# The squared lengths of q and k: turned on TensorE, squared on ScalarE and summed on VectorE, in place of two-column products

**Profile.** One profiled execution on the slowest core, in us unless ns is written; L12 is line 12 of the kernel. 1 busy time (PEld: TensorE's weight loads), 2 busy tenths in 40 slices (PEclk: granted clock), 3 DMA queues, 4 the chain that ended last, 5 costly groups with the idle time before them and its releaser, 6 DMA issues. The chain is left out here.

```text
span 1810.8 us, 41166 instructions
## 1 busy us (share of the span) xinstructions
PE 1562.3 (86%) x17619; PEld 1299.9 (72%) x17620; DVE 1124.3 (62%) x1681; ACT 858.2 (47%) x1072; POOL 820.3 (45%) x947
## 2 busy tenths in 40 slices
PE   7589999999999998488999999999999999975834
PEld 6457777777777776367887888788888878864712
DVE  6557777777777752644656656565665657434397
ACT  4324555455455541544565546555554655423135
POOL 0147768876877750544524343454424444301000
PEclk9869999999999998688898988999888899976956
DMA  5232122212222100111111110111111021101010
GB/s 215 55 56 46 37 49 52 46 37 55 46 46 43 37 2 1 55 27 40 36 28 37 39 33 16 40 36 38 31 34 37 13 51 19 46 7 48 17 45 24
DMA packets 202993, 73.36 MB, mean 41 GB/s; under 512 B 184188, under 2 KB 193468, under 8 KB 201532
## 3 DMA queue, kind: packets, MB, share of 16 engines
q1 hardware_dynamic: 202812, 70.74, 16.8%
HBM read 43.18 MB, written 8.39 MB: 28 GB/s over the span
## 5 line engine op out<-in xcount | busy, mean ns | idle before, releaser
L893 DVE TENSOR_REDUCE a_chunk_max<-a_ps_r 128x1 f32<-128x402 f32 x512 | 287.4, 575 | 124.3 <-PE a_ps_r L712 113.6
L850 ACT ACTIVATE a_probs<-a_ps_s 128x1024 f32<-128x1024 f32 (+1 forms) x208 | 213.2, 1025 | 260.1 <-PE a_ps_s L740 250.4
L1903 DVE SCALAR_TENSOR_TENSOR d_conv<-d_pj,d_tap_cols,d_conv 128x504 f32<-128x504 f32 x336 | 245.3, 733 | 64.7 <-ACT d_conv L1701 56.6
L657 POOL TENSOR_TENSOR a_probs_lo<-a_probs 128x1024 bf16<-128x1024 f32 x128 | 241.0, 1892 | 69.1 <-ACT a_probs L850 68.7
L712 PE MATMUL a_ps_r<-a_k_both,a_q_twice 128*128 128x402 f32 x512 | 205.0, 407 | 30.1 <-DVE a_chunk_max L893 18.8
L739 PE MATMUL a_ps_s<-a_q_twice,a_k_both 128*128 128x512 f32 (+1 forms) x416 | 176.8, 425 | 0.0
L740 PE MATMUL a_ps_s<-a_q_max,a_k_hi 72*128 72x512 f32 (+1 forms) x416 | 165.3, 397 | 0.0
L756 PE MATMUL a_ps_acc<-a_v_hi,a_probs 128*128 128x65 bf16 (+1 forms) x1664 | 152.4, 195 | 0.2
L757 PE MATMUL a_ps_acc<-a_v_lo,a_probs 128*128 128x64 bf16 (+1 forms) x1664 | 150.2, 194 | 0.0
L712 PEld LDWEIGHTS a_ps_r<-a_k_both,a_q_twice 128*128 128x128 f32 x512 | 100.1, 196 | 65.5 <-DVE a_chunk_max L893 31.9
L1701 ACT ACTIVATE d_conv<-d_pj,d_tap_cols 128x512 f32<-128x512 f32 x112 | 76.5, 683 | 116.7 <-PE d_pj L1384 116.5
(11 more groups left out here) (358 smaller groups left out, 3946.5 us busy)
## 6 DMA issues: line engine op xcount, KB each, us to landing
f_wts<-in_L_xattn_packed_dram SPq DMA_DIRECT2D x8, 1056.0 KB, 14.2
a_q_twice<-q_split SPq DMA_DIRECT2D x32, 256.0 KB, 5.9
a_k_hi<-a_k_both SPq DMA_DIRECT2D x16, 400.2 KB, 3.9
a_kv<-in_ctx_dram SPq DMA_DIRECT2D x16, 384.0 KB
a_q_max<-q_split SPq DMA_DIRECT2D x16, 256.0 KB, 3.4
d_raw_qk<-in_L_attn_qk_dram SPq DMA_DIRECT2D x16, 256.0 KB, 2.7
inv_back<-d_inv_both SPq DMA_DIRECT2D x16, 256.0 KB, 2.0
d_x_both<-inv_back SPq DMA_DIRECT2D x128, 32.0 KB, 2.4
```

Of the source, the lines that this page charges most:

```text
L657: nc.gpsimd.tensor_tensor(probs_lo[0:w, g % LO_RING, :], probs[0:w, g % RING, :], upper[0:w, g % RING, :], ALU.subtract).then_inc(s["lo_po ...
L850: nc.scalar.activation(probs[0:width(k), g % RING, :], ps_s[g % 2][0:width(k), :], ACT.Exp).then_inc(s["exp_done"], 1)
L893: nc.vector.tensor_reduce(chunk_max[:, rows, c:c + 1], bank[:, 0:MC], AX_X, ALU.max).then_inc(freed[u % 2], 1)
L1903: ins = nc.vector.scalar_tensor_tensor(out=dst, in0=src[:, :, 0:T - d], scalar=taps[:, col, TAPS - 1 - d:TAPS - d], in1=dst, op0=ALU.mult, ...
```

**Timings so far.**

| what | before |
|---|---|
| time, median of 3 | 1817.28 us |
| time of the profiled execution | 1812.67 us |
| its span | 1810.8 us |
| TensorE products, busy | 1562.3 us (86%) |
| TensorE weight loads, busy | 1299.9 us (72%) |
| VectorE, busy | 1124.3 us (62%) |
| ScalarE, busy | 858.2 us (47%) |
| GpSimd, busy | 820.3 us (45%) |
| mean granted TensorE clock | 0.899 of 2.4 GHz |

**Computes.**

```python
B, T, D = (16, 64, 256); H, DK, DV = (32, 48, 96)     # as the kernel runs it
q = silu(short_conv(h @ Wq, conv_q_w)).reshape(b, t, H, DK)
k = silu(short_conv(h @ Wk, conv_k_w)).reshape(b, t, H, DK)
v = silu(short_conv(h @ Wv, conv_v_w)).reshape(b, t, H, DV)
l2norm = lambda x: x * rsqrt(sum(x * x, axis=-1, keepdims=True) + 1e-6)
q, k = l2norm(q), l2norm(k)
g = -exp(A_log) * softplus(h @ Wa + dt_bias); beta = sigmoid(h @ Wb)
# per token, for every head
S = S * exp(g); delta = (v - k @ S) * beta; S = S + outer(k, delta); o = (q * DK ** -0.5) @ S
o = rmsnorm(o, gnorm_w) * silu(h @ Wg)
```

**Change tried.** The unsquared `kq` is turned by TensorE, 128 tokens at a time, so that tokens lie on the partitions; four turned blocks fill one bank of `PJ`, and a pair needs four such banks (q in two halves, k in two halves). ScalarE squares each bank into `sq` or `sk`. VectorE sums the 64 columns of each head, adds the small constant, and makes `mult` and `q_eps` as before. `head_sel` is gone. Banks that hold turned blocks are freed by the square, all other banks by VectorE as before. On ScalarE q's squares now stand behind k's Silu, and in the start of the stage the exponential of pair 1 stands behind its squares.

```diff
             for p in range(2):
                 both("q", p)
                 both("k", p)
-                uses.append(("len", p))
+                uses.extend([("sq", p, k) for k in range(4)])
...
                 if even and quad >= 1:
                     uses.append(("out", quad - 1, 2))
                 if far:
-                    uses.append(("len", i + 2))
+                    uses.extend([("sq", i + 2, 0), ("sq", i + 2, 1)])
                 if even and quad >= 1:
                     uses.append(("out", quad - 1, 3))
+                if far:
+                    uses.extend([("sq", i + 2, 2), ("sq", i + 2, 3)])
...
+        def freed(eng, count):
+
+            if count > 0:
+                last = order[count - 1]
+                mine = [u for u in order[:count] if (u[0] == "sq") == (last[0] == "sq")]
+                need(eng, "squared" if last[0] == "sq" else "pj_freed", len(mine))
...
-            def lengths(p, t):
-
-                u = use["len", p]
-                need(pe, "squared", 2 * p + t + 1)
-                if t == 0:
-                    need(pe, "pj_freed", u - 1)
-                for n in range(NT):
-                    o = n * 4 + 2 * t
-                    last = nc.tensor.matmul(PJ[:, u % 2, o:o + 2], (sq, sk)[t][:, n * P:(n + 1) * P], head_sel[:], start=True, stop=True)
-                if t == 1:
-                    last.then_inc(s["lengths_done"], 1)
+            def turn_for_lengths(p, k):
+
+                u, (t, half) = use["sq", p, k], divmod(k, 2)
+                need(pe, "silu_done", convs["qk"[t], p] + 1)
+                freed(pe, u - 1)
+                for n in range(4):
+                    toks = slice((4 * half + n) * P, (4 * half + n + 1) * P)
+                    last = nc.tensor.transpose(PJ[:, u % 2, n * P:(n + 1) * P], kq[:, 1 - t, toks], ident[:])
+                last.then_inc(s["qk_turned"], 1)
...
                     if results:
                         out_proj(quad - 1, 2)
                     if far:
-                        lengths(j + 1, 0)
+                        turn_for_lengths(j + 1, 0)
+                        turn_for_lengths(j + 1, 1)
                     if results:
                         out_proj(quad - 1, 3)
                     if far:
-                        lengths(j + 1, 1)
+                        turn_for_lengths(j + 1, 2)
+                        turn_for_lengths(j + 1, 3)
...
                     o_turn(quad, 0)
                     if far:
-                        lengths(j + 1, 0)
+                        turn_for_lengths(j + 1, 0)
+                        turn_for_lengths(j + 1, 1)
                         gate_proj(quad + 1, 3)
-                        lengths(j + 1, 1)
+                        turn_for_lengths(j + 1, 2)
+                        turn_for_lengths(j + 1, 3)
                         decay_sums(j + 1)
...
             def squares(p, t):
-                need(act, "silu_done", convs["qk"[t], p] + 1)
                 need(act, ("w_done", "d_done")[t], 2 * p - 2)
-                nc.scalar.activation((sq, sk)[t], kq[:, 1 - t], ACT.Square).then_inc(s["squared"], 1)
+                for half in range(2):
+                    k = 2 * t + half
+                    need(act, "qk_turned", 4 * p + k + 1)
+                    nc.scalar.activation((sq, sk)[t][:, half * 512:(half + 1) * 512], PJ[:, use["sq", p, k] % 2, :], ACT.Square).then_inc(s["squared"], 1)
...
                         silu("q", j + 1)
                         tap("k", j + 1, 0)
-                        squares(j + 1, 0)
                         tap("k", j + 1, 1)
                         silu("k", j + 1)
+                        squares(j + 1, 0)
                         squares(j + 1, 1)
                         decays(j + 1)
...
                         gate_silu(quad + 1, 1)
-                        squares(j + 1, 0)
                         tap("k", j + 1, 1)
                         gate_silu(quad + 1, 2)
                     ot_copy(quad, 0)
                     if far:
                         silu("k", j + 1)
+                        squares(j + 1, 0)
+                        gate_silu(quad + 1, 3)
                         squares(j + 1, 1)
-                        gate_silu(quad + 1, 3)
                         decays(j + 1)
...
-            def lengths(p):
-                u = use["len", p]
-                need(dve, "lengths_done", p + 1)
+            def lengths(p, t):
+                need(dve, "squared", 4 * p + 2 * t + 2)
+                nc.vector.tensor_reduce(ssq[:, t], (sq, sk)[t].rearrange("p (n h c) -> p n h c", h=2, c=T), AX_X, ALU.add).then_inc(s["summed"], 1)
+                need(dve, "summed", 2 * p + t + 1)
+                if t == 0:
+                    nc.vector.tensor_scalar(q_eps[:, p % 3], ssq[:, 0], 1e-6, DK * 1e-5, ALU.add, ALU.mult).then_inc(s["stat_chain"], 1)
+                    return
                 need(dve, "root_ready", p)
-                nc.vector.tensor_scalar(stat[:].rearrange("p n c -> p (n c)"), PJ[:, u % 2, 0:4 * NT], 1e-6, None, ALU.add).then_inc(s["pj_freed"], 1)
-                need(dve, "pj_freed", u + 1)
-                nc.vector.reciprocal(rsq[:], stat[:, :, 2:4]).then_inc(s["stat_chain"], 1)
-                need(dve, "stat_chain", 2 * p + 1)
+                nc.vector.tensor_scalar(stat[:], ssq[:, 1], 1e-6, None, ALU.add).then_inc(s["stat_ready"], 1)
+                need(dve, "stat_ready", p + 1)
                 need(dve, "decay_m_ready", p)
-                nc.vector.tensor_tensor(mult[:], rsq[:], beta_tok[:, :, 2 * p:2 * p + 2], ALU.mult).then_inc(s["mult_ready"], 1)
-                nc.vector.tensor_scalar(q_eps[:, p % 3], stat[:, :, 0:2], DK * 1e-5, None, ALU.mult).then_inc(s["stat_chain"], 1)
+                nc.vector.reciprocal(mult[:], stat[:]).then_inc(s["stat_chain"], 1)
+                need(dve, "stat_chain", 2 * p + 2)
+                nc.vector.tensor_tensor(mult[:], mult[:], beta_tok[:, :, 2 * p:2 * p + 2], ALU.mult).then_inc(s["mult_ready"], 1)
...
                     if far:
-                        lengths(j + 1)
+                        lengths(j + 1, 0)
                     if results:
                         add(quad - 1, 3)
+                    if far:
+                        lengths(j + 1, 1)
```

More of the change, by code:

```diff
@@ L991, in delta_phase @@
         vs = m.sb("d_vs", [P, 2, TOK])
-        head_sel = m.sb("d_head_sel", [P, 2])
         upto = m.sb("d_upto", [P, T])
@@ L1010, in delta_phase @@
         eye16 = m.sb("d_eye16", [P, BLK, BLK])
-        stat, rsq = m.sb("d_stat", [P, NT, 4]), m.sb("d_rsq", [P, NT, 2])
+        ssq, stat = m.sb("d_ssq", [P, 2, NT, 2]), m.sb("d_stat", [P, NT, 2])
         root, mult = m.sb("d_root", [P, NT, 2]), m.sb("d_mult", [P, NT, 2])
@@ L1040, in delta_phase @@
                  "qk_hi_ready wv_hi_ready wg_hi_ready wo_hi_ready qk_ready wv_ready wg_ready wo_ready "
-                 "pj_filled pj_freed tap3 conv_step silu_done squared lengths_done "
-                 "g_rows_ready decay_summed decay_ready stat_chain mult_ready decay_m_ready root_ready "
+                 "pj_filled pj_freed tap3 conv_step silu_done squared qk_turned summed "
+                 "g_rows_ready decay_summed decay_ready stat_ready stat_chain mult_ready decay_m_ready root_ready "
                  "kk_done weighed af_ready ag_ready blocks_gone lanes_loaded sweep_step inv_ready inv_gone x_loaded "
@@ L1098, in projected, with taps_done @@
             return 2 * convs[kind, x] + half + 1
-        def freed_by(*u):
-            return use[u] + 1
+        def freed(eng, count):
[3 more added lines that the diff above has]
+                need(eng, "squared" if last[0] == "sq" else "pj_freed", len(mine))
+        def taps_done(kind, x):
+            return sum(1 for u in order[:use[kind, x, 1] + 1] if u[0] != "sq")
         def columns(kind, x):
@@ L1227, in _ @@
             pool.wait_ge(s["zero_raw"], 2)
-            for t in (af[:], ag[:], yb[:], head_sel[:], mask_f[:], mask_g[:], bias, after):
+            for t in (af[:], ag[:], yb[:], mask_f[:], mask_g[:], bias, after):
                 run(nc.gpsimd.memset(t, 0.0))
@@ L1235, in _ @@
                 rows = slice(64 * h, 64 * h + 64)
-                run(nc.gpsimd.memset(head_sel[rows, h:h + 1], 1.0))
                 select(upto[rows], ALU.is_ge, 0, [[1, T]], -1, 0.0)
@@ L1564, in _ @@
             decay_sums(0)
-            lengths(0, 0)
-            lengths(0, 1)
+            for k in range(0, 2):
+                turn_for_lengths(0, k)
+            for k in range(2, 4):
+                turn_for_lengths(0, k)
             pairs(0, 0)
@@ L1583, in _ @@
             decay_sums(1)
-            lengths(1, 0)
-            lengths(1, 1)
+            for k in range(0, 2):
+                turn_for_lengths(1, k)
+            for k in range(2, 4):
+                turn_for_lengths(1, k)
             for i in range(GP):
@@ L1704, in silu @@
                 c = convs[kind, x]
-                need(act, "pj_freed", freed_by(kind, x, 1))
```

(21 more changed lines are left out.)

**Estimate beforehand.** TensorE, busy 809 of 885 us in the recurrent stage, was taken as closest to a limit. Eight even turns at +0.5 us, seven odd at -0.4 us and about +1 us at the start made +2 us: about 1819 us, range 1803 to 1836.

**After the run.** Slower: a run takes 0.85% more time than it did.

The changed kernel takes 1827.49 us in the median (1821.58 to 1829.39 us, 6 runs) against 1814.72 us before (1806.26 to 1818.54 us, 6 runs): 1.0085 times the time before, with a 95% interval from 1.0052 to 1.0118. It is slower by 0.85%, some 12.8 us. The predicted range from 1803 to 1836 us around 1819 us holds the time; the likeliest of its three cases, within 0.5%, did not come.

What follows compares the result with a forecast made beforehand.

Steps and rivals of the forecast that it cites:

- the likeliest of its three cases: Whole kernel: time within 0.5% of before, chance 0.42; against 0.25 for faster by over 0.5% and 0.33 for slower.
- An even turn: Recurrent stage, even turns: each loses 0.5 us to a scale 1.2 to 1.6 us later, about 1 us of it hidden.
- The two-column products: TensorE, each pair: two runs of 1.92 us give way to turns, about 1.8 us saved, 28 us in all at most.
- Most of the gain is lost: Recurrent stage: turned halves wait for projection banks, and the exponential with its 1.28 us table load follows the late squares.
- Even turns also lose through GpSimd: Even turns: decay weights already wait for the scale, 10.0 us in 5; the scale comes 1.2 to 1.6 us later.
- VectorE's two sums of 1.2 us: VectorE, each pair: 2.4 us of new sums mostly fit into its 4.4 us wait for the old products.
- Odd turns gain 0.4 us: Recurrent stage, odd turns: each of seven becomes about 0.4 us shorter.
- The start loses 1 us: Start of the recurrent stage: about 1 us is lost there, once.

**Why the prediction was right, and where its steps were not.**

The main cause of the loss of 0.85% is one late ScalarE instruction. The exponential of the decays stands behind k's squares on ScalarE, as it did before, but these squares now wait for blocks that TensorE turns behind an output projection. The exponential empties the bank that the next pair products write, so TensorE stands for it: 3.11 us for each even pair, 30.8 us in all 16 pairs. In the pair looked at, it then works on at a mean clock of 0.55 for 11 us. With the exponential put between q's and k's squares in the even turns and nothing else altered, the kernel took 1792.93 us, 0.9884 (0.9858 to 0.9910) of the time before and 34.6 us less than the changed kernel. With TensorE's order altered instead, so that it does other work in that stand, the ratio was 0.9970 (0.9945 to 0.9996). So the rest of the change is a gain of 21 us (by the ratio) to 24 us (by the medians, 1817.16 - 1792.93), and the late exponential costs more than that.

The prediction was 1819 us, no change, in a range that held 1827.49 us. That the total came so near is luck, as two terms of its sum were too small and of opposite sign. An even turn, from one k Silu to the next, was to lose 0.5 us and lost 2.4 us in the profiled executions; an odd turn was to gain 0.4 us and gained 1.9 us. With the prediction's eight even and seven odd turns and the 5.0 us that the profile shows for the start, the measured sizes add up to 11 us, near the 12.8 us lost.

- *The two-column products (the old way to the lengths) cost 1.92 us in each of 32 runs; against the turns that is 28 us at most.* As a bound on the gain it held: 21 to 24 us came once the exponential was early. As the price of the products it was too small. With half of the products left out of the kernel before (and the lengths therefore changed), 31 us of TensorE's time, the kernel took 0.9680 (0.9626 to 0.9735) of its time, 58 us less. The step took a product's price to be its duration. In the trace of the kernel before, the granted clock falls to 0.51 right behind the first run of these products, and the output products there start 0.21 us apart; in the changed kernel they start 0.12 us apart at a clock of 1.00.
- *Most of the gain is lost, since the exponential with its table load comes after the squares.* This named the right instruction and the wrong victim. The price, +0.5 us for an even turn, was that of a scale (`mult`, for which GpSimd waits) 1.2 to 1.6 us later. In the even turns the scale did not come later: in one of them it was done 7.2 us behind k's Silu, against 7.1 us before. What came later was the end of the exponential, at 7.6 in place of 3.4 us, and what waited was TensorE, for the bank. The mean even turn grew by 2.4 us, from 52.1 to 54.6 us, and fell to 49.2 us when the exponential was put ahead of k's squares. A list of what each engine's next instruction waits for would have shown that the pair products need the exponential; the waits of the kernel before had no such row.
- *Even turns also lose through GpSimd, which waits for the scale.* With the weight copy put ahead of the exponential, GpSimd began its decays as soon as the exponential ended, and the ratio was 1.0118 (1.0093 to 1.0144), no better than the changed kernel's 1.0085.
- *VectorE's two sums of 1.2 us fit into its wait of 4.4 us a pair.* Right. They measured 1.22 us each, and with the sums cut to 0.29 us the ratio was 1.0088 (1.0060 to 1.0115), the same as with whole sums.
- *Odd turns gain 0.4 us.* Too small: 1.9 us in the profiled executions (52.1 to 50.2 us). Which part of the change gives it was not tried. It need not be the new way to the lengths: with the exponential alone held back in the kernel before, the odd turns were 1.2 us shorter too in the profiled execution.
- *The start loses 1 us.* Too small: the profile shows 1.8 us more up to pair 0 and 5.0 us up to pair 2. Up to pair 0 the granted clock had already fallen ahead of the first changed instruction, so no cause in the change is shown. From there to pair 2 all five profiled kernels with the change lost time, 1.6 to 6.9 us; why was not tried.

What stays open: when the exponential was held back in the kernel before, until the two-column products were done, only 0.35% was lost (1.0035, 1.0014 to 1.0057), although it ended up to 7.5 us behind k's Silu, as late as in the changed kernel. TensorE stood for 1.21 us there, not 3.11 us, yet in the profiled execution the mean even turn grew by 3.1 us and the odd one shrank by 1.2 us. So the late exponential is shown as the cause in the changed kernel, and its price depends on what lies around it. How the low clock and the stand share that price is not shown: the 23.1 us behind the k Silu of pair 10, the even pair looked at, have the same mean clock of 0.78 before and after the change, and 1.00 with the exponential ahead of k's squares.

**What to carry to other kernels.**

When work moves from one engine to another, read the written order of every engine it passes through, and ask of each instruction behind the moved one which buffer it frees and who waits for that buffer. Here a wait that no profile of the kernel before showed took back more than the whole gain. An instruction that frees a bank belongs ahead of work whose input comes late, and a stand of TensorE should be priced with the slower clock that follows it.

**What the runs showed of the hardware.**

Small products can be followed by a lower clock although TensorE's records show it busy throughout. In the kernel before, 16 records of a two-column product (weights 128x128, 1.92 us, no stand between them) are followed by output products that start 0.21 us apart, and the granted clock is 1.00 during the two-column products and 0.51 in the 3.5 us behind them, the lower of the two levels, 1.2 GHz. Where eight turns of 128x128 stand in their place (1.22 us), the same products start 0.12 us apart at a clock of 1.00. Two of these starts in the kernel before, and then in the changed kernel:

```profile
1278.83 0.41 PE L1408 MATMUL d_pj<-d_wo_hi,d_ot_lo 128*128 128x256 f32 x1
1279.04 0.41 PE L1408 MATMUL d_pj<-d_wo_hi,d_ot_hi 128*128 128x256 f32 x1
```

```profile
1287.01 0.28 PE L1413 MATMUL d_pj<-d_wo_hi,d_ot_hi 128*128 128x256 f32 x1
1287.12 0.28 PE L1413 MATMUL d_pj<-d_wo_lo,d_ot_hi 128*128 128x256 f32 x1
```

A change of ScalarE's table cost 1.28 us and no more in the place looked at: in the changed kernel the square ends at 1290.72 us, the load runs from 1290.74 us for 1.28 us, and the exponential starts at 1292.03 us.
